# Ranking tokens with signs summed on ScalarE and one masked equality pass on VectorE

**Trace summary.** One profiled execution on the slowest core, in us unless ns is written; L12 is line 12 of the kernel. 1 busy time (PEld: TensorE's weight loads), 2 busy tenths in 40 slices (PEclk: granted clock), 3 DMA queues, 4 the chain that ended last, 5 costly groups with the idle time before them and its releaser, 6 DMA issues. The chain is left out here.

```text
span 2362.0 us, 43623 instructions
## 1 busy us (share of the span) xinstructions
PE 1906.6 (81%) x16810; PEld 1420.0 (60%) x16810; DVE 1985.6 (84%) x3337; ACT 1508.8 (64%) x2228; POOL 540.9 (23%) x822
## 2 busy tenths in 40 slices
PE   0321339898988888888856899999999999999978
PEld 0311337777777777777743466666666666666656
DVE  5997147878788888888855699999999999999997
ACT  4422227676767666767645677877777777777773
POOL 1233525344435444344310000001010000000001
PEclk9655669999999999999977899999999999999999
DMA  4345273747565665666503000000000000000000
GB/s 137 99 117 177 62 160 98 148 120 147 120 148 120 139 132 134 134 140 122 124 25 127 1 6 11 6 16 1 16 11 6 16 11 6 11 6 11 11 1 16
DMA packets 197327, 170.69 MB, mean 72 GB/s; under 512 B 23035, under 2 KB 192946, under 8 KB 195906
## 3 DMA queue, kind: packets, MB, share of 16 engines
q1 hardware_dynamic: 190989, 162.93, 29.0%
q0 software_dynamic: 4608, 4.66, 0.7%
q10 hardware_dynamic: 1525, 0.31, 0.1%
HBM read 98.26 MB, written 69.55 MB: 71 GB/s over the span
## 5 line engine op out<-in xcount | busy, mean ns | idle before, releaser
L1654 PE MATMUL L<-W2S,E 128*128 128x384 f16 x2112 | 525.2, 328 | 20.0 <-DVE low L1739 10.6
L1656 PE MATMUL L<-W2S,E 128*128 128x192 f16 x2112 | 519.8, 247 | 0.0
L1725 DVE TENSOR_TENSOR E<-E,SP 128x3072 f16<-128x3072 f16 x242 | 432.7, 1792 | 0.0
L981 DVE SCALAR_TENSOR_TENSOR PTL<-TB,PTH 128x512 f16<-128x512 f32 (+1 forms) x496 | 299.3, 611 | 91.9 <-ACT PTH L974 88.6
L1633 PE MATMUL L<-E,W1S 128*128 128x384 f16 x1056 | 346.1, 328 | 15.2 <-DVE E L1725 12.5
L974 ACT ACTIVATE PTH<-TB 128x512 f16<-128x512 f32 (+1 forms) x496 | 265.9, 536 | 135.9 <-PE TB L764 116.4
L956 ACT ACTIVATE P<-S,least 128x512 f32<-128x512 f32 x408 | 278.1, 682 | 114.0 <-DVE P L1005 110.3
L1634 PE MATMUL L<-E,W1S 128*128 128x384 f16 x1056 | 346.1, 328 | 0.0
L1635 PE MATMUL L<-E,W1S 128*128 128x384 f16 x1056 | 345.8, 328 | 0.0
L1005 DVE TENSOR_SCALAR_CACHE_REDUCE P<-S,least_tail 128x512 f32<-128x512 f32 x408 | 301.6, 739 | 18.1 <-issue 17.4
L1654 PEld LDWEIGHTS L<-W2S,E 128*128 128x128 f16 x2112 | 207.6, 98 | 162.2 <-DVE E L1725 14.2
(11 more groups left out here) (264 smaller groups left out, 4042.8 us busy)
## 6 DMA issues: line engine op xcount, KB each, us to landing
skew_dram<-U SPq DMA_DIRECT2D x64, 480.0 KB, 5.9
Z<-skew_dram SPq DMA_DIRECT2D x64, 480.0 KB, 4.2
QKS<-parts_dram SPq DMA_DIRECT2D x288, 98.4 KB, 4.7
parts_dram<-XP SPq DMA_DIRECT2D x24, 590.6 KB, 5.1
ST<-in_L_ffn_w_dram SPq DMA_DIRECT2D x4, 1536.0 KB, 18.6
ST<-in_L_ffn_w_dram SPq DMA_DIRECT2D x2, 3072.0 KB, 17.1
w_dram<-W2S SPq DMA_DIRECT2D x2, 3072.0 KB, 13.4
W2S<-w_dram SPq DMA_DIRECT2D x2, 3072.0 KB, 13.6
```

The lines of the kernel that those rows point to most:

```text
L981: nc.vector.scalar_tensor_tensor(PTL[0:rows, k % 2, 0:cols], turned_bank(k, rows, cols), PSCALE, PTH[0:rows, k % 2, 0:cols], ALU.mult, ALU ...
L1654: nc.tensor.matmul(L2[:, o:o + 2 * D], E[:, slot(u, m), 0, k, t], w, start=(m == 0 and k == 0), stop=False)
L1656: last = nc.tensor.matmul(L2[:, o + D:o + 2 * D], E[:, slot(u, m), 1, k, t], W2S[:, :, m * CP + k, 0, :], start=False, stop=last_k)
L1725: nc.vector.tensor_tensor(out, at, by, ALU.mult).then_inc(basis_ready, 1)
```

**Timings so far.**

| | before |
|---|---|
| median of three runs | 2,365.25 us |
| profiled execution, its own time | 2,363.74 us |
| span of its trace | 2,362.0 us |
| busy share of the span | TensorE 81%, VectorE 84%, ScalarE 64%, GpSimd 23% |
| busy from 60 to 240 us, a sum of nine stretches of 20 us | VectorE 155.5 us, ScalarE 55.2 us, GpSimd 57.5 us |
| last place ready, first instruction of the next block | 230.0 us, 242.8 us |

**Reference program.**

```python
def _L0_tok_ref(x, gamma, beta, w, b):
    mu = jnp.mean(x, axis=-1, keepdims=True)
    var = jnp.mean(jnp.square(x - mu), axis=-1, keepdims=True)
    xn = (x - mu) * jax.lax.rsqrt(var + LN_EPS) * gamma + beta
    scores = jnp.einsum('bnd,d->bn', xn, w) + b[0]
    k = int(N * KEEP_RATIO)
    _, idx = jax.lax.top_k(scores, k)          # equal scores: lower index first
    x_kept = jnp.take_along_axis(x, idx[..., None], axis=1)
    return x_kept
...
h = _L0_tok_ref(x, ...)
h = h + _L0_attn_ref(_layernorm(h, axis=-1), ...)
h = h + _L0_ffn_ref(_layernorm(h, axis=-1), L0_ffn_w1, L0_ffn_w2)
```

**Change tried.** ScalarE takes the sign of every score less the token's own and sums the signs in the same instruction: the number above less the number below. The mask of VectorE's equality pass now holds 1 for earlier tokens and -1 for all others, so that half the sum of both, plus 375 and the batch's offset, is the same row as before. The counting pass of VectorE is gone. The order changes too: the W1 pieces keep one batch each, batch 4 comes ahead of the first half of W2, batches 5 and 6 behind it, and batch 7 stands between the row scale of the last half and its low parts.

```diff
+    nscore = sb("nscore", [TP, B * TC], F32)
+    signs = SQ[:, :, :, :].rearrange("p i c d -> p i (c d)")
...
-            nc.gpsimd.affine_select(out=earlier[:, :, :], in_=earlier[:, :, :], compare_op=ALU.is_gt, fill=0.0,
+            nc.gpsimd.affine_select(out=earlier[:, :, :], in_=earlier[:, :, :], compare_op=ALU.is_gt, fill=-1.0,
...
-            nc.gpsimd.iota(row0[:, :].rearrange("p (b c) -> p b c", c=TC), pattern=[[N, B], [0, TC]], base=0,
+            nc.gpsimd.iota(row0[:, :].rearrange("p (b c) -> p b c", c=TC), pattern=[[N, B], [0, TC]], base=N // 2,
...
+            def compare(b):
+                act.wait_ge(scores_in[b % 2], 16 * (b // 2 + 1))
+                for c in range(TC):
+                    k = b * TC + c
+                    if k >= 2:
+                        act.wait_ge(signed, k - 1)
+                    nc.scalar.activation(signs[:, c % 2, 0:N], ALLS[:, b % 2, :], ACT.Sign,
+                                         bias=nscore[:, k:k + 1], accum_out=above[:, k:k + 1]).then_inc(signed, 1)
+
+            act.wait_ge(nscore_ready, 1)
+            for piece in range(MC):
+                scale_rows(piece)
+                high_parts(piece)
+                compare(piece)
+            compare(MC)
+            scale_rows(MC)
+            high_parts(MC)
+            compare(MC + 1)
+            compare(MC + 2)
+            scale_rows(MC + 1)
+            compare(MC + 3)
+            high_parts(MC + 1)
...
+            nc.vector.tensor_scalar(nscore[:, :], score[:, :], -1.0, None, ALU.mult).then_inc(nscore_ready, 1)
...
-                    chain.lag(nc.vector.tensor_scalar(junk[:, 0, :], ALLS[:, b % 2, :], score[:, k:k + 1], 0.0,
-                                                      ALU.is_gt, ALU.add, accum_out=above[:, k:k + 1]))
-                    chain.lag(nc.vector.scalar_tensor_tensor(junk[:, 1, :], ALLS[:, b % 2, :], score[:, k:k + 1],
+                    chain.lag(nc.vector.scalar_tensor_tensor(junk[:, c % 2, :], ALLS[:, b % 2, :], score[:, k:k + 1],
                                                              earlier[:, c, :], ALU.is_equal, ALU.mult,
                                                              accum_out=ties[:, k:k + 1]))
                 dve.wait_ge(dve_chain, chain.n)
+                dve.wait_ge(signed, TC * (b + 1))
...
-                nc.vector.tensor_tensor(place[:, s], above[:, s], row0[:, s], ALU.add).then_inc(place_ready, 1)
+                nc.vector.scalar_tensor_tensor(place[:, s], above[:, s], 0.5, row0[:, s], ALU.mult, ALU.add)\
+                  .then_inc(place_ready, 1)
...
-            for b in range(B):
-                if b < MC:
-                    if b + 1 < MC:
-                        row_scale(b + 1)
-                    i = low_parts(b, i)
-                elif b % 2 == 0:
-                    row_scale(MC + (b - MC) // 2)
-                else:
-                    i = low_parts(MC + (b - MC) // 2, i)
-                ranks(b)
+            for piece in range(MC):
+                if piece + 1 < MC:
+                    row_scale(piece + 1)
+                low_parts(piece)
+                ranks(piece)
+            ranks(MC)
+            row_scale(MC)
+            low_parts(MC)
+            ranks(MC + 1)
+            ranks(MC + 2)
+            row_scale(MC + 1)
+            ranks(MC + 3)
+            low_parts(MC + 1)
```

More of the change, by code:

```diff
@@ L123, in select_and_prepare @@
     ident_ready = sem("ident_ready")
+    nscore_ready = sem("nscore_ready")
+    signed = sem("signed")
     place_ready = sem("place_ready")
@@ L252, in _, with scale_rows @@
                           score[:, :].rearrange("p (b c) -> p b c", c=TC)).then_inc(score_out, 16)
-            i = 0
-            for piece in range(MC + 2):
+            def scale_rows(piece):
                 act.wait_ge(w_max, piece + 1)
@@ L261, in _, with high_parts @@
                                          scale=winv[0:HALF, piece:piece + 1]).then_inc(w_scaled, 1)
+            def high_parts(piece):
+                i = first_turn[piece]
                 for f in range(W1F if piece < MC else W2F):
@@ L347, in row_scale, with low_parts @@
                                             -1.0 / (6.0 * WSCALE), None, ALU.mult).then_inc(p2_ready, 1)
-            def low_parts(piece, i):
+            def low_parts(piece):
+                i = first_turn[piece]
                 for f in range(W1F if piece < MC else W2F):
@@ L354, in low_parts @@
                     i += 1
-                return i
             def ranks(b):
```

**Forecast.** The prediction took VectorE, hardly resting, to bound the first stage before, and ScalarE, near 16 us a piece, the W1 pieces after. Terms of -12, -3.5 and +7 gave -8.5 us: 2,357 us, range 2,346 to 2,365.

**Outcome.** The edit hardly moved the run time (-0.38%).

| | before | after |
|---|---|---|
| median of six runs of each | 2,365.41 us | 2,354.64 us |
| lowest and highest | 2,362.38 and 2,369.36 us | 2,353.41 and 2,360.35 us |
| profiled execution, its own time | 2,363.74 us | 2,353.8 us |
| span of its trace | 2,362.0 us | 2,352.0 us |
| last place ready, first instruction of the next block | 230.0, 242.8 us | 212.9, 232.1 us |

The ratio after to before is 0.9962, with a 95% interval of 0.995 to 0.9973: faster by 10.8 us. The first block ends 10.7 us earlier (242.84 - 232.14), so all of the gain lies in it.

What follows compares the result with a forecast made beforehand.

Steps and rivals of the forecast that it cites:

- W1 term: Four W1 pieces of the first block: ScalarE near 16 us a piece where VectorE needed about 20, 12 us gained.
- W2 term: First block, place of batch 3 to that of batch 7: 88.5 us against 92, 3.5 us gained.
- end term: First block after the last place: copies, subtractions and store take some 20 us, not 13, so 7 us given back.
- Sign and Copy need different tables: ScalarE: about 1.3 us of load at each of twelve changes, ending at 2,372 us; chance of slower overall 0.11.
- the scores pass the W2 load: Score rows of batches 4 and 6 pass the 3 MB load on their queue, ending near 2,345 us; no own chance given.

**Why the prediction was right.**

It forecast 2,357 us, faster by 8.5 us, from three terms: 12 us gained over the four W1 pieces, 3.5 us gained in the W2 part, 7 us given back after the last place. The kernel took 2,354.64 us, 10.8 us faster, and the direction, the total and the causes of the first and the last term hold. But that the total came out so well is in part luck: two terms missed in opposite ways, the first by 8.2 us and the second by 6.6.

- **The main cause of the gain** is the counting pass taken off VectorE, with the signs on a ScalarE that had time. With the signs alone, in the order of before, the first block ended 14.9 us earlier (242.84 to 227.98 us) and the kernel took 2,349.06 us where before took 2,365.45. The new order alone cost 12.6 us of that block's end (255.42 us) and made 2,378.63 us. So the change is one part that earns and one that spends: with the signs in place, the new order ends the block 4.2 us later than the old one (232.14 and 227.98 us). Counted from the place of batch 3, where the two orders part, it costs 6.0 us (114.4 and 108.4 us), all of it after the last place (19.5 and 13.0 us).
- **The W1 term was too small**: 12 us forecast, 20.2 measured (place of batch 3 at 117.73 instead of 137.97 us). The prediction took ScalarE, at near 16 us a piece, for the slower engine (its four parts add up to 15.4), and it needed 13.8. Most of this lay in the signs: 1.1 us each had been reckoned by adding the read of the sum to 0.9 us, but the trace has the next Sign start 0.91 us after the last (83.78 and 84.69 us), while the read of the sum, 0.19 us, overlaps both. Six of them take 5.4 and not 6.6 us. The copies took 4.3 us (79.47 to 83.78) and not 5. ScalarE was then no slower than VectorE, whose piece also takes 13.8 us (places at 76.92 and 90.69 us) and has no wait from there to the place of batch 2 (104.49 us). In all eight batches VectorE waited for signs once, 7.1 us in batch 7. On the Sign itself, the Trainium skill's page "ScalarE: Activation LUTs", section "What ACT_TABLE_LOAD costs", gives about 280 ns plus 0.833 ns an element for an ACTIVATE with a bias for each partition, which makes 905 ns for 750 (an estimate from that page); the trace agrees, with 911 ns. The same section has ACTIVATEs back to back overlap by about 93 ns; here the read of a sum starts 0.10 us before its Sign ends (84.59 and 84.69 us).
- **The W2 term had the wrong sign**: 3.5 us gained forecast, 3.1 us lost measured, in a stretch of 95.0 us where 88.5 had been given. The mechanism was named: the score rows of batches 4 and 6 stand behind a 3 MB load on the same queue, and VectorE reaches them sooner. The size was not: no wait for the rows was worked out in the 88.5 us. The rows of batch 4 were issued at 110.65 us and used at 132.08 us, 21.4 us later, and VectorE waited 14.19 and 13.46 us for the two rows. The records of single DMA packets show why: on that queue the first packet of the rows starts at 125.80 us, after all 96 of the load (111.23 to 124.27 us). The Trainium skill's page "DMA: Bandwidth & Descriptors", section "Queues, rings and completion order", says that each DMA engine consumes the descriptors of a ring in their order; these packets agree. With only the issues swapped, rows ahead of the load, the stretch took 75.8 us, the block ended 18.8 us earlier, at 213.30 us, and the kernel took 2,336.08 us. That is what the place behind the load in SyncE's program costs in this order of the batches. It is not all that the lighter VectorE runs into: with the signs in the order of before, where the row scale comes ahead of these rows, the stretch took 95.4 us, with waits for the loads (9.67 and 10.28 us) and for signs (7.1 us twice) instead.
- **The end term held**: 7 us forecast, 6.4 measured. After the last place the kernel now has 8.8 us of low parts and about 10 us of store, 19.5 in all, where the scatter took 13.0. With the rest of the new order kept it is still the better end: with the low parts of the last half put back ahead of batch 7 (one run), the place of that batch came at 224.06 instead of 212.68 us and the block ended 4.9 us later, 1.2 of which stood already at the place of batch 3. VectorE makes its pass of batch 7 while ScalarE scales the last half (199.75 to 205.3 us), and ScalarE's signs of batch 7 start at once behind that scaling, where it would otherwise wait for TensorE's first transposes.
- **Neither rival came**: that Sign and Copy need different tables of ScalarE, with a load at each change, would have ended at 2,372 us, but no table load lies between the signs and the copies. The last one of the block is that ahead of the square root, at 54.26 us, 1.28 us long. That the scores pass the W2 load, for 2,345 us, did not happen either, as the packets above show; with the rows issued first the time was 2,336.08 us.

The gain lies in the first block to within the noise: the block is shorter by 10.7 us, the span by 10.0 us, and the medians are 10.8 us apart.

**What to carry to other kernels.**

Moving a pass to an engine with time pays where the first engine had no idle time; here that was the W1 part, 20.2 us gained for 24 of the 48 passes, some 24 us by their mean of 989 ns. The other 24 passes gained nothing, as the stretch there met the next waits (a 3 MB load and what stands behind it on the queue). When an engine gets faster, look at the queues it will reach sooner, and issue small rows that are needed first ahead of the large load that is needed later. An order that fills gaps should be measured apart from the change that it comes with: this one cost about 6 us. With the rows issued ahead of the loads it ended the block at 213.30 us, 14.7 us ahead of the old order without that swap (227.98 us); the old order with the swap was not measured, so which order is the better one then stays open.

**What the runs showed of the hardware that was not expected.**

A row load of 366 KB that was issued 0.4 us behind a 3 MB load on the same queue could be used 21.4 us after its issue, 21.8 us after the load's own; in the run with the rows first the load itself could be used after 18.2 us (issued at 110.40, used at 128.56 us). Behind the load, the first packet of the rows started 15.2 us after their issue; with the rows first it started 0.9 us after it (104.89 and 105.75 us), and the last one at 109.81 us. And a Sign with a running sum costs no more time in a row than its own 0.91 us: the read of the sum, listed with 192 ns in the groups, runs from 84.59 to 84.78 us, across the point at 84.69 us where one Sign ends and the next starts.
